# A batch-pair kernel: the mixing kernel's chain by single batch, all turns of h ahead of the convolutions, and the output banks copied out by ScalarE and added by GpSimd

**Profile.** How to read it: one execution, slowest core, us unless ns; L and a number is a source line. 1 busy time by engine, 2 the same in 40 slices (tenths; PEclk the granted TensorE clock), 3 DMA queues, 4 the chain that set the end, 5 groups by cost and what they waited for, 6 DMA issues and landing times.

```text
span 843.5 us, 12589 instructions
## 1 busy us (share of the span) xinstructions
PE 816.7 (97%) x3965; PEld 675.6 (80%) x3965; DVE 614.9 (73%) x1678; ACT 390.8 (46%) x693; POOL 254.6 (30%) x293
## 2 busy tenths in 40 slices
PE   6999999999999999999999999999999999999974
PEld 5878888888888888888888888888888888888852
DVE  4564858777785868778686877778687777958466
ACT  3644455453536445354635544453644535364232
POOL 1002051342315143341515234241613433151124
PEclk9999999999999999999999999999999999999988
DMA  8011003030020203011030202002020301101002
GB/s 272 2 51 51 1 1 100 1 101 0 26 74 0 99 0 99 0 56 44 0 99 0 99 0 93 6 12 87 0 99 0 99 0 44 56 0 51 1 1 101
DMA packets 24147, 38.53 MB, mean 46 GB/s; under 512 B 2304, under 2 KB 6656, under 8 KB 24128
## 3 DMA queue, kind: packets, MB, share of 16 engines
q1 hardware_dynamic: 23984, 38.02, 13.5%
q0 software_dynamic: 144, 0.26, 0.1%
HBM read 21.50 MB, written 16.78 MB: 45 GB/s over the span
## 4 chain that ended last, share of the span: by engine, by line
PE 94%; DVE 2%; ACT 2%; DMA 1%; issue 1%; POOL 0%; SPq 0%; DVEq 0%; POOLq 0%
PE ring L250 38%; PE gram L250 23%; PE ring L320 9%; PE gram L320 5%; PE gram L322 4%; PE ring L322 4%; PE gram L348 3%; PE gram L300 2%; PE gram L377 2%; PE rows L355 2%; DMA kernels<-in_w_lang_t 1%; PE ring L300 1%; PE ring L270 0%; ACT h L522 0%; DVE st L684 0%
## 5 line engine op out<-in xcount | busy, mean ns | idle before, releaser
L538 ACT ACTIVATE q_sb<-gram 128x512 f32<-128x512 f32 x64 | 38.0, 594 | 161.6 <-PE gram L250 161.5
L250 PE MATMUL ring<-w_vo_hi,hT_hi 128*128 128x512 f32 x256 | 105.2, 411 | 0.0
L250 PE MATMUL ring<-w_vo_half,hT_lo 128*128 128x512 f32 x256 | 100.5, 393 | 0.0
L250 PE MATMUL ring<-w_vo_lo,hT_hi 128*128 128x512 f32 x256 | 100.4, 392 | 0.0
L662 DVE TENSOR_TENSOR v_lo<-ring,v_hi 128x512 fp32r<-128x512 f32 x64 | 44.2, 690 | 76.5 <-ACT v_hi L499 76.5
L250 PE MATMUL gram<-y_hi,hT_hi 128*128 128x512 f32 x256 | 99.8, 390 | 0.0
L250 PE MATMUL gram<-y_hi,hT_lo 128*128 128x512 f32 x256 | 99.8, 390 | 0.0
L250 PE MATMUL gram<-y_lo,hT_hi 128*128 128x512 f32 x256 | 99.7, 389 | 0.0
L788 DVE SCALAR_TENSOR_TENSOR h1s_lo<-h,h1s_hi 128x512 fp32r<-128x512 f32 x64 | 44.9, 704 | 49.1 <-POOL h L197 48.7
L979 POOL TENSOR_SCALAR c_ve<-mv 128x4 f32<-128x4 f32 (+1 forms) x17 | 4.5, 264 | 250.7 <-DVE mv L695 250.7
L499 ACT ACTIVATE y_hi<-ring 128x512 fp32r<-128x512 f32 x83 | 49.1, 591 | 64.8 <-PE ring L322 63.6
(11 more groups left out here) (176 smaller groups left out, 1939.7 us busy)
## 6 DMA issues: line engine op xcount, KB each, us to landing
x_in<-in_x SPq DMA_DIRECT2D x64, 256.0 KB, 2.9
out<-x SPq DMA_DIRECT2D x60, 256.0 KB, 2.0
kernels<-in_w_lang_t SPq DMA_DIRECT2D x4, 256.0 KB, 3.8
x<-in_w_grav_t SPq DMA_DIRECT2D x4, 256.0 KB, 8.1
x_in<-in_w_v SPq DMA_DIRECT2D x1, 1024.0 KB, 7.7
q_sb<-in_w_o_t SPq DMA_DIRECT2D x1, 1024.0 KB, 9.9
out<-x_in SPq DMA_DIRECT2D x4, 256.0 KB, 3.3
bias_b<-in_bias POOLq DMA_DIRECT2D x1, 256.0 KB, 7.3
```

Source lines behind the costliest of these rows:

```text
L250: mm = pe.matmul(dst, lhs(a, t), rhs(b, t), start=(t == 0 and (a, b) == passes[0]), stop=(t == terms - 1 and (a, b) == passes[-1]))
L538: act.activation(q_sb[:, c, :], GRAMS[c], ACT.Copy).then_inc(S["q_copied"], 1)
```

**Old kernel.**

- median of 3 runs: 844.77 us (843.29 to 846.0)
- the profiled execution: 845.26 us, its span 843.5 us
- PE busy: 816.7 us, 97% of the span
- DVE busy: 614.9 us, 73%
- ACT busy: 390.8 us, 46%
- POOL busy: 254.6 us, 30%
- mean granted TensorE clock: 0.993
- PE in each 12 us window from 376 to 460 us: 12.00 us busy

**Computes.**

```
x: (32, 256, 512), adj: (256, 256) of 0 and 1, weights 512 x 512
h   = relu(layernorm(x))
z_l, z_g, v = h @ W_lang.T, h @ W_grav.T, h @ W_V.T
zn  = z_l / |z_l|
A_l = max(zn zn^T, 0) * not_eye * adj
A_g = exp(-|z_g[n] - z_g[m]|^2 / (2 sigma^2)) * not_eye * adj
K   = w_l * A_l / rowsum(A_l) + (1 - w_l) * A_g / rowsum(A_g)
x1  = x + (K v) @ W_O.T
h1  = relu(layernorm(x1))
out = x1 + (adj * adj)^T h1 + bias
```

**Patch.** The rows of the squares and of the norms are spread for one batch at a time (squares in the one half of the bank `rows`, norms in the other), and the steps that hang on them (reciprocal norms, distance, sum of the cosines, the first exponential and its sum) are done by batch too. All four turns of h come before the four convolutions. In all pairs but the last, ScalarE copies the convolution's banks to `q_sb` (`take_output`), and GpSimd adds them to x1 (`add_output`), where VectorE added them from PSUM (`finish`). The mixing of the kernels comes earlier among VectorE's splits of y.

```diff
-        TURNS_AND_OUTPUTS = [("hT_lo", 0), ("hT_lo", 1), ("out_ready", 0), ("hT_lo", 2), ("out_ready", 1), ("hT_lo", 3),
-                             ("out_ready", 2), ("out_ready", 3)]
+        TURNS = [("hT_lo", j) for j in range(4)]
+        OUTPUTS = [("out_taken", j) for j in range(4)]
...
-                    if kind == L and j == 2:
+                    if kind == L and j == 1:
...
-            def spread(column, done):
-                for c in range(C):
-                    b, k = divmod(c, NC)
-                    mm = pe.transpose(rows[:, b, k * P:(k + 1) * P], column[:, c:c + 1].to_broadcast([P, P]), ident[:])
-                mm.then_inc(S[done], 1)
-
-            def spread_squares(p, first=False):
-                if first:
-                    pe.wait_ge(S["c_inexact"], 2)
-                after(pe, "kl_sum", C, p - 1, C)
-                after(pe, "dg_g", C, p, C)
-                spread(sq, "mm_bcg")
-
-            def spread_norms(p):
-                after(pe, "sqb", 1, p, 1)
-                after(pe, "rn_ready", 1, p, 1)
-                spread(rn, "mm_bcl")
+            def spread_rows(p, b, first=False):
+
+                if b == 0:
+                    if first:
+                        pe.wait_ge(S["c_inexact"], 2)
+                    after(pe, "sqb", GP, p - 1, GP)
+                    after(pe, "kl_sum", C, p - 1, C)
+                else:
+                    after(pe, "sqb", GP, p, 1)
+                    after(pe, "kl_sum", C, p, NC)
+                after(pe, "dg_g", C, p, NC * (b + 1))
+                for k in range(NC):
+                    column = sq[:, NC * b + k:NC * b + k + 1].to_broadcast([P, P])
+                    pe.transpose(rows[:, 0, k * P:(k + 1) * P], column, ident[:])
+                after(pe, "rn_ready", GP, p, b + 1)
+                for k in range(NC):
+                    column = rn[:, NC * b + k:NC * b + k + 1].to_broadcast([P, P])
+                    mm = pe.transpose(rows[:, 1, k * P:(k + 1) * P], column, ident[:])
+                mm.then_inc(S["mm_rows"], 1)
...
-                if is_last(p) and (name, j) == ("out_ready", 3):
-                    return bank(name, j, p, ("v_lo", C, p, 3))
+                if is_last(p) and (name, j) == ("out_taken", 2):
+                    return bank(name, j, p, ("v_lo", C, p, 2))
+                if is_last(p) and (name, j) == ("out_taken", 3):
+                    return bank(name, j, p, ("out_ready", C, p, 1))
...
-                project_v(p, (1,), first)
-                spread_squares(p, first)
-                project_v(p, (2,), first)
-                spread_norms(p)
+                spread_rows(p, 0, first)
+                project_v(p, (1, 2), first)
+                spread_rows(p, 1)
                 project_v(p, (3,), first)
-                for name, j in TURNS_AND_OUTPUTS:
-                    if name == "hT_lo":
-                        turn_h_chunk(p, j)
-                    elif not first:
+                for j in range(DC):
+                    turn_h_chunk(p, j)
+                if not first:
+                    for j in range(C):
                         convolve(p, j, passes)
...
-            def copy_sq_rows(p):
-                after(act, "mm_bcg", 1, p, 1)
-                act.activation(sq_b[:], rows[:], ACT.Copy).then_inc(S["sqb"], 1)
+            def copy_sq_rows(p, b):
+                after(act, "mm_rows", GP, p, b + 1)
+                act.activation(sq_b[:, b, :], rows[:, 0, :], ACT.Copy).then_inc(S["sqb"], 1)
+
+            def take_output(q):
+
+                for c in range(C):
+                    after(act, "mm_l", C, q, c + 1)
+                    act.activation(q_sb[:, c, :], ring_bank("out_taken", c), ACT.Copy).then_inc(S["out_taken"], 1)
...
+                scale_g(q, 0)
                 split_y(p, L, (0, 1))
-                scale_g(q, 0)
-                split_y(p, L, (2,))
                 scale_g(q, 1)
-                split_y(p, L, (3,))
+                split_y(p, L, (2, 3))
...
-                split_hi(p, "mm_v", "v_lo", v[0], "v_hi", (0, 1))
-                copy_sq_rows(p)
+                split_hi(p, "mm_v", "v_lo", v[0], "v_hi", (0,))
+                copy_sq_rows(p, 0)
                 clamp_distance(p, 0)
+                split_hi(p, "mm_v", "v_lo", v[0], "v_hi", (1,))
+                gauss(p, 0)
+                split_hi(p, "mm_v", "v_lo", v[0], "v_hi", (2,))
+                copy_sq_rows(p, 1)
                 clamp_distance(p, 1)
-                split_hi(p, "mm_v", "v_lo", v[0], "v_hi", (2,))
-                gauss(p, 0)
-                gauss(p, 1)
                 split_hi(p, "mm_v", "v_lo", v[0], "v_hi", (3,))
                 halve(p + 1, "mm_t", lambda j: ring_bank("hT_lo", j))
+                if not first:
+                    take_output(p - 1)
+                gauss(p, 1)
...
-                copy_sq_rows(LAST)
-                for b in range(GP):
-                    clamp_distance(LAST, b)
-                    gauss(LAST, b)
+                copy_sq_rows(LAST, 0)
+                clamp_distance(LAST, 0)
+                gauss(LAST, 0)
                 split_hi(LAST, "mm_v", "v_lo", v[0], "v_hi", (1,))
+                copy_sq_rows(LAST, 1)
+                clamp_distance(LAST, 1)
+                gauss(LAST, 1)
                 normalise_h1(LAST - 1, (0,))
...
-            def sum_cosine(p):
-                after(dve, "mm_bcl", 1, p, 1)
-                for c in range(C):
-                    b, k = divmod(c, NC)
-                    after(dve, "kl_mask", GP, p, b + 1)
-                    dve.tensor_tensor_reduce(kl[b][:, k, :], kl[b][:, k, :], rows[:, b, :], 1.0, 0.0,
+            def sum_cosine(p, b):
+                after(dve, "mm_rows", GP, p, b + 1)
+                after(dve, "sqb", GP, p, b + 1)
+                after(dve, "kl_mask", GP, p, b + 1)
+                for k in range(NC):
+                    c = NC * b + k
+                    dve.tensor_tensor_reduce(kl[b][:, k, :], kl[b][:, k, :], rows[:, 1, :], 1.0, 0.0,
                                              ALU.mult, ALU.add, sum_l[:, c:c + 1]).then_inc(S["kl_sum"], 1)
...
                 split_y(p, L, (0,))
-                sum_gauss(q, 0)
+                sum_gauss(q, 1)
                 split_y(p, L, (1,))
-                sum_gauss(q, 1)
-                split_y(p, L, (2, 3))
                 mix(q, 0)
+                split_y(p, L, (2,))
                 mix(q, 1)
+                split_y(p, L, (3,))
                 split_y(p, G, (0, 1, 2))
                 kernel_lo(q)
                 split_y(p, G, (3,))
...
+                distance(p, 0)
+                sum_cosine(p, 0)
                 split_lo(p, "v_hi", "v_lo", v, "v_lo", (1,))
-                distance(p, 0)
+                sum_gauss(p, 0)
+                split_lo(p, "v_hi", "v_lo", v, "v_lo", (2,))
                 distance(p, 1)
-                split_lo(p, "v_hi", "v_lo", v, "v_lo", (2,))
-                sum_cosine(p)
+                sum_cosine(p, 1)
                 factor_l(p)
                 split_lo(p, "v_hi", "v_lo", v, "v_lo", (3,))
-                for name, j in TURNS_AND_OUTPUTS:
-                    if name == "hT_lo":
-                        twice_rest(p + 1, lambda j: ring_bank("hT_lo", j), (j,))
-                    elif not first:
-                        finish(q, (j,))
+                twice_rest(p + 1, lambda j: ring_bank("hT_lo", j))
...
-                distance(LAST, 1)
+                sum_cosine(LAST, 0)
                 shift(before, mv1, rs1, nm1, "rstd1", "norm1")
                 v_lo(1)
-                sum_cosine(LAST)
+                distance(LAST, 1)
+                sum_cosine(LAST, 1)
                 factor_l(LAST)
...
-            def inverse_norms(p):
-                after(pool, "dg_l", C, p, C)
+            def inverse_norms(p, b):
+                at = slice(NC * b, NC * b + NC)
+                after(pool, "dg_l", C, p, NC * (b + 1))
                 standing_alone(pool)
-                pool.tensor_scalar(nrm2c[:], nrm2[:], 2.0 * EPS * EPS, None, ALU.max).then_inc(S["nrm_c"], 1)
-                after(pool, "nrm_c", 1, p, 1)
-                after(pool, "col_l", 4, p - 1, 4)
-                pool.tensor_tensor(rn[:], nrm2c[:], neg_half[:], ALU.pow).then_inc(S["rn_ready"], 1)
+                pool.tensor_scalar(nrm2c[:, at], nrm2[:, at], 2.0 * EPS * EPS, None, ALU.max).then_inc(S["nrm_c"], 1)
+                after(pool, "nrm_c", GP, p, b + 1)
+                if b == 0:
+                    after(pool, "col_l", 4, p - 1, 4)
+                pool.tensor_tensor(rn[:, at], nrm2c[:, at], neg_half[:, at], ALU.pow).then_inc(S["rn_ready"], 1)
+
+            def add_output(q):
+                for c in range(C):
+                    after(pool, "x1_bias", C, q, c + 1)
+                    after(pool, "out_taken", C, q + 1, c + 1)
+                    pool.tensor_tensor(x1[:, c, :], x1[:, c, :], q_sb[:, c, :], ALU.add).then_inc(S["out_ready"], 1)
...
```

(37 more changed lines are left out.)

**Estimate beforehand.** The prediction took PE (TensorE) to bound the kernel away from head and tail. From 844.8 us it took 4 us at the attention and 1 us in the tail, about 840; likeliest 840.3 us, range 836 to 846.

**Outcome.** Slower: a run takes 1.3% more time than it did.

The changed kernel takes 855.65 us (median of 5 runs, 853.58 to 857.33) against 844.77 us: a ratio of 1.0126, 95% interval 1.0109 to 1.0143. It is slower by 10.9 us.

A forecast was written before the change was run, and what follows sets the result against it.

The forecast's parts named there:

- The two gains: Attention in the middle, 0.27 us x 15 pairs = 4 us, and the tail's wait for the mixed kernels, 1 us.
- a cost that it put at nothing: Handing over norms and rows by batch: batch 0's half can start four microseconds earlier, at no cost.
- TensorE bounds the kernel, and a win can come only where it waits: Away from head and tail PE is always busy, its matmul count unchanged, so the change wins only where PE waits.
- The kernels are mixed earlier, and 0.27 us a pair are won at the attention: Attention's second matmul: 0.17 us wait on kT_lo goes, plus 0.1 us at the kernels' turn; 15 pairs, 4 us.
- The finer hand-over should cost nothing: Reciprocal norms and rows by batch: batch 0's half starts four microseconds earlier, before its rows are wanted; cost nothing.
- about 5 us: Time left to DVE for batch 0 between the two turns of the rows, at 412.37 and 415.58.
- The adds on GpSimd fit before x1 is wanted: Output adds moved to GpSimd, 4 x 1.3 us, fit in its idle time before x1 is wanted again.
- The tail gives 1 us: Tail: of PE's 5.3 us wait for mixed kernels 1 us goes; v and gauss steps still hold the chain.
- The strongest way to the other side: Shared bank of rows and copies queued behind ACT's halving: PE waits 0.6 us a pair, 8 us lost, 848 us.

**Why the prediction was wrong.**

The prediction was about 840 us, faster by 5; the kernel takes 855.65 us, slower by 10.9. The two gains that it added up were there; a cost that it put at nothing, 1.25 us in each pair, was three times their sum.

- **The main cause** is contention between GpSimd and VectorE for their operands in SBUF. The change moved the sum of batch 0's exponentials to the stage in which GpSimd adds the bias to x1, four adds of 1.3 to 1.5 us one after the other. There one half of the sum takes 1.49 us and a `tensor_scalar` of 128 x 2 numbers 1.13 us, where they take 0.42 and 0.17 us with GpSimd idle. VectorE is busy for 2.0 us more in a pair (611.6 us in all, and 583.1 us without the bias adds; 28.5 us over 14 pairs). Its last low part of v starts 0.48 us after the first convolution, where it would start 0.84 us before it. So the low parts of v and of the turned h free two of the convolutions' banks late, and TensorE waits for them in each of 14 pairs: 5.04 us from the first convolution to the next y in place of 3.76. With nothing but GpSimd's bias adds left out the kernel took 839.5 us against 845.2 us before, and the waits were gone: a pair took 48.07 us in place of 49.32, and 13 such steps make 16.3 us, where the two times are 16.2 us apart. With the new output adds left out instead it took 856.0 us.
- **TensorE bounds the kernel, and a win can come only where it waits:** right, but only half used. The other side of it is that a TensorE with no slack loses whatever any chain becomes late by. The prediction looked for slack to win and did not ask how much slack the stage of the turns had to lose: with GpSimd quiet v_lo leads the first convolution by 0.84 us, and the held-up steps cost some 2 us.
- **The kernels are mixed earlier, and 0.27 us a pair are won at the attention:** right. From the turn of the kernels to the second matmul of the attention it was 3.20 us and is 2.93 us. Without the bias adds, and so without the held-up sum, a pair takes 48.07 us against 48.39 us before; over 13 steps that is 4.2 us, and the prediction had 4. That run lacks work of GpSimd's only; TensorE's is all there.
- **"The finer hand-over should cost nothing":** this step failed, and it is the one that turned the sign. It was right of the hand-over between TensorE, GpSimd's roots and the rows, where TensorE does not wait. But it put the steps of VectorE that move with the hand-over at nothing, without asking what they take in their new place: the sum and its `tensor_scalar` take 3.2 us there and 1.0 us with GpSimd's bias adds away. The trace before had the warning: where GpSimd moved x (to 380.06 us), that `tensor_scalar` took 0.46 us instead of 0.17 and ended at 380.09. The "about 5 us" that it gave VectorE for batch 0 between the two turns of the rows does not follow from its rows, which are 3.2 us apart; the changed kernel has 5.9 us there. Of GpSimd the prediction asked only whether its adds fit in its idle time, not what runs beside them.
- **The adds on GpSimd fit before x1 is wanted:** right. In the pair looked at they end at 385.85 us, the moves of x at 388.8 us, and x1 is first wanted at 397 us.
- **The tail gives 1 us:** right. The wait for the last pair's mixed kernels went from 5.3 to 3.7 us, and from the last regular pair to the end the kernel takes 104.7 us in place of 105.8.
- **The strongest way to the other side** named the right symptom, 0.6 us of wait in each of 14 pairs, for the wrong reason (the shared bank of rows, and ScalarE's queue): TensorE waits neither for the rows nor for a copy of ScalarE's. That the 0.6 us agree is luck. Its price of 8 us was for the one wait; the wait ahead of it and the slower restarts make it 1.28 us a pair, 5.04 less 3.76.
- **The order of the turns** has a share. With turns and convolutions interleaved again, and the slow sum kept, the kernel took 851.2 us. That is 6.9 us more than the kernel before, timed beside it, where the changed kernel had 10.9.
- Moving the two apart was harder than it looks. With the bias adds held until the sum was done they held up the factors of the cosine instead, a 0.17 us step taking 1.21 us, and the kernel took 859.2 us. With the sum moved to the next stage it lay under the output adds, took 1.29 and 1.50 us for its halves, delayed the attention by 0.88 us, and the kernel took 851.2 us.

Which steps are held up can be read from the rows: those whose inputs all lie in SBUF (the sum over mask and kernels, the product with c_rn) and `tensor_scalar` from SBUF to SBUF. A `reciprocal` among them, in the run with the held bias adds, kept its 0.18 us while GpSimd was adding, and steps with one input in PSUM (the distance, the sum of the cosines, the low parts) kept theirs. That a held-up step ends when GpSimd's add ends (424.42 and 424.40; 428.05 and 428.04) fits a step that waits for the rest of the add, and not one that runs more slowly beside it. The Trainium skill states this rule in "SBUF — State Buffer", section "Who interferes with whom": a DVE instruction with two SBUF inputs contends with a GpSimd instruction that reads SBUF; by its section "Summary: rules for kernel authors" the second to issue is blocked until the first finishes. By that rule, the traces agree for the sum and the product. One step does not fit: the small product for h1 (128 x 4 numbers, both inputs in SBUF) starts in both kernels while a GpSimd step on h1 is under way, and takes 0.65 us in the kernel before (at 403.49) but 0.15 us in the changed one (at 410.14). Why it was let through there is not shown. The section "Who interferes with whom" says also that `tensor_scalar` can enter a two-port mode, which contends with GpSimd too. The held-up `tensor_scalar` rows fit that; no run here shows the mode itself.

What stays open: no run kept all of the work and was free of the contention, so whether the new order can be had with a bias that is added elsewhere is not shown. How the 1.28 us divides between the order of the turns and the delay of v_lo and hT_lo is known only from the one interleaved run, which kept the contention; the interleaved order without it was not run, nor was the kernel before without its bias adds.

**What to carry to other kernels.**

When a step moves on VectorE, look at what GpSimd does at the new place, and price the step by rows in which the two ran together. In a kernel bound by TensorE ask of each stage which chain ends last and by how much it leads: here 0.84 us of lead stood against 2 us of delay. A small step can be the costly one: a 0.17 us instruction on 128 x 2 numbers took 1.13 us in each pair.

**What the hardware showed that was not expected.**

- The price of such a collision does not go by the size of VectorE's step but by what is left of GpSimd's: 128 x 2 numbers took 1.13 us, a 128 x 256 sum 1.49 us, beside adds of 1.3 to 1.5 us.
- GpSimd pays little where its add is under way first: its bias add took 1.38 us on average in the changed kernel and 1.29 us before.
- It can be the one that pays. Of its four steps that make h1 (128 x 512 numbers each) the first, with VectorE idle, took 0.77 us and the other three 1.27 to 1.30 us. Beside each of these VectorE started a low part of h1, with both inputs in SBUF, within 0.05 us of it, and kept its usual 0.7 us. The kernel before has the same (0.77, then 1.30 to 1.32 us).
- The totals of the page hide it. VectorE gave up 56 additions of 0.68 us, 38 us in all, and its busy time fell by 3 us only (614.9 to 611.6 us); the mean of the sum over mask and kernels had risen from 503 to 809 ns over its 64 instructions.
